# A fourth buffer for the values, reciprocals and spread rows of a head pair, and half the DMA scratch

## The chip, the cores and the metric

The kernel runs on the 8 cores of one Trainium2 chip. Each core works on two of the sixteen sequences and sends nothing to the others. The metric is device time in microseconds of the slowest core: 1298.53 us is the median of three runs, which lie between 1297.21 and 1306.21.

## What is computed

One transformer layer with its norms behind the sublayers, on x of shape 16 x 2048 x 1024 in float32, 16 heads of 64, causal:

```
q, k, v = projections of x
attn    = softmax(q k^T / 8 + causal mask)
x = layernorm(x + (attn v) Wo^T)
xr, xk  = mixes of x with x shifted by one token (mu_r, mu_k)
x = layernorm(x + sigmoid(xr Wr) * (relu(xk Wk)^2 Wv))
```

## The kernel before, in words

**Tiling.** A core's 2 x 2048 tokens are cut into eight spans of 512 tokens, called g (0 to 7). Heads go in eight pairs, t (0 to 7), so that 128 partitions hold the two heads of a pair. Thus there are 64 pairs (g, t) in a core, numbered i = 8 g + t, and they run one after another. Pair i attends to 4 (g mod 4) + 4 blocks of 128 keys, two blocks to a unit; in span 0 a pair has two units only, so pairs follow each other fast there.

**One pair on its way.** For each unit TensorE writes scores (line 563) into one of two PSUM tiles S, ScalarE takes the exponential into the bfloat16 tiles P (677), VectorE masks the diagonal ones (754), and TensorE multiplies P with the values into the one PSUM bank PVb (586) and sums P with a matrix of ones into the one PSUM bank DEN (607). After the last unit of the pair:

- VectorE copies PVb to `u_s[i % NU]` (line 762, step "u"), which frees PVb for pair i + 1; before that it waits until POOL has scaled pair i - NU (`s_scale`, 761).
- VectorE writes the reciprocals of DEN to `rec[i % NU]` (767, step "r"), which frees DEN, waiting first for the spread of pair i - NU (766).
- SyncE spreads the four bands of 32 rows of `rec` over the 128 partitions of `rb[i % NU]` by eight DMAs of 32 KB (968, step "r" of its order), after a wait for the scaling of pair i - NU (963).
- POOL (GpSimd) waits for the eight DMAs (907) and multiplies `u_s` by `rb` into QO (909, step "s"), from which the output projection reads.

TensorE's first value product of pair i + 1 (586) waits for the copy of pair i, and its first DEN product (607) for the reciprocal of pair i. NU is 3. The last pair goes another way, in four quarters on VectorE (step "L", 769 to 775).

**Beside the pairs.** Between these units TensorE works through the dense items (463: projections, feed-forward products; 509: transposes), as matmuls of 32 output rows each where attention runs beside them. Their weights go through a ring of four slots of 1 MB. POOL issues all loads of weights (882 at the start, 893 after it) and of the transposed input (880, 898): 28 + 7 + 96 + 2 = 133 DMAs in the program. SyncE issues the writes of the bfloat16 copies of the weights (952, 958), the loads of x (979), and the stores of y.

**Order.** Each engine follows a string in ORDER, one letter a step, strictly in order. POOL's begins "xxwwsswswss": two loads of input, two of weights, the scalings of pairs 0 and 1, a load of weights, the scaling of pair 2, a load, the scalings of pairs 3 and 4. SyncE's begins "CKllllrrrrr": constants, the six copies of the first weights out to HBM, four loads of x, then the spreads. VectorE's begins "vmmmurmmurmmurmmur": mask, copy and reciprocal by pairs.

Of the kernel before, what the change touches and what calls it, by code (L numbers as in the profile page):

```python
# [27 lines left out]
NP = 6  # L28
NR = 3
NX = 4  # L30
NU = 3

UNITS = [(g, t, j) for g in range(G) for t in range(NPAIR) for j in range(0, 4 * (g % NSP) + 4, 2)]
# [4 lines left out]
def last_unit(g, t):  # L39
    return UNIT_OF[g, t, 4 * (g % NSP) + 2]  # L40
# [219 lines left out]

def build_nc():
    nc = bass.Bass("TRN2", target_bir_lowering=False)

    x_h = nc.dram_tensor("x", [SEQS, T, D], F32, kind="ExternalInput").ap()
    xt_h = nc.dram_tensor("xt", [G, 128, NCH * SPW], F32, kind="ExternalInput").ap()
# [10 lines left out]
    with ctx:  # L277
        def sb(name, shape, dt):
            return ctx.enter_context(nc.sbuf_tensor(name, shape, dt))
# [4 lines left out]
        def sem(name):  # L284
            return ctx.enter_context(nc.semaphore(name))
# [21 lines left out]
        tmp += krelu  # L307
        rec = [sb(f"rec{i}", [128, 256], F32) for i in range(NU)]
        rb = [sb(f"rb{i}", [128, 512], F32) for i in range(NU)]
        mhalf = sb("mhalf", [128, 4], F32)  # L310
        u_s = [sb(f"u_s{i}", [128, 512], F32) for i in range(NU)]
        idf = sb("idf_s", [128, 128], BF16)
# [55 lines left out]
        d_x = [sem(f"d_x{i}") for i in range(8)]  # L368
        d_spread = [sem(f"d_spread{i}") for i in range(NU)]
        d_y = [sem(f"d_y{i}") for i in range(4)]  # L370
# [330 lines left out]
        def vector_program():  # L701
# [33 lines left out]
            for step in built_order("DVE"):  # L735
# [22 lines left out]
                elif step == "u":  # L758
                    ve.wait_ge(s_values, last_unit(i // NPAIR, i % NPAIR) + 1)
                    if i >= NU:  # L760
                        ve.wait_ge(s_scale, i - NU + 1)
                    vector.tensor_copy(out=u_s[i % NU][:], in_=PVb[:]).then_inc(s_pair, 1)  # L762
# [237 lines left out]
def _get_nc():  # L1000
    if "nc" not in _NC_CACHE:
        _NC_CACHE["nc"] = build_nc()
    return _NC_CACHE["nc"]
# [49 lines left out]
```

## Time and profile before

| What | us |
|---|---|
| Runs: median of 3 (lowest, highest) | 1298.53 (1297.21, 1306.21) |
| Profiled execution, device time | 1303.44 |
| Its span on the slowest core (core 1) | 1301.7 |
| Spans of the eight cores | 1286.9 to 1301.7 |
| TensorE busy on core 1 | 1219.5 |

The profile is of one execution; its span goes from the first to the last instruction of a core, and its device time lies 1.7 us above that. The rows name PE for TensorE, DVE for VectorE, ACT for ScalarE, POOL for GpSimd and SPq for SyncE's queue; a number behind L is a line of the kernel; "<-" in a bracket names what ended the idle time. The granted clock is 1.00 at 2.4 GHz and 0.50 at 1.2 GHz.

### The profile page before, as it was taken

How to read it: one execution, taken by the hardware profiler on the slowest of the kernel's cores; microseconds unless marked ns; L12 is line 12 of the kernel's file. 1: busy time of each engine (PE TensorE's matmuls, PEld its weight loads, DVE VectorE, ACT ScalarE, POOL GpSimd, SP SyncE). 2: the span in 40 equal slices, each digit the busy share in tenths (PEclk: the TensorE clock that was granted, in tenths of full speed). 3: DMA queues.
4: the chain of work that ended last, by engine and by line, in shares of the span. 5: the costliest groups of instructions: out<-in, count | busy, mean ns of one | idle time of the engine just before them, and what ended most of it. 6: DMA issues, size and time to landing. Idle time of an engine off the chain costs nothing.

```text
span 1301.7 us, 49153 instructions; the slowest of 8 cores (1286.9 to 1301.7 us)
## 1 busy us (share of the span) xinstructions
PE 1219.5 (94%) x20676; PEld 616.9 (47%) x20676; DVE 661.1 (51%) x949; ACT 731.5 (56%) x966; POOL 358.3 (28%) x477
## 2 busy tenths in 40 slices
PE   5988998999989999999998999989998999889997
PEld 2445554444444444546654454544444444444454
DVE  0023466446672455723666365644658244562796
ACT  1344656666676676754335454656657677367231
POOL 4002114411153111413115311352116311152162
PEclk9998999999999999999999999999999999899999
DMA  9997336774522355234664447352362227432321
GB/s 132 210 267 155 125 99 165 167 199 148 180 78 81 108 194 164 101 115 139 213 218 139 117 151 224 130 143 92 136 211 79 80 78 229 146 139 81 113 85 65
DMA packets 55368, 185.46 MB, mean 142 GB/s; under 512 B 12016, under 2 KB 28144, under 8 KB 39920
## 3 DMA queue, kind: packets, MB, share of 16 engines
q0 software_dynamic: 19152, 117.45, 31.6%
q1 hardware_dynamic: 36000, 64.86, 16.0%
q8 instruction: 168, 2.75, 0.9%
q14 instruction: 48, 0.39, 0.1%
HBM read 157.36 MB, written 31.46 MB: 145 GB/s over the span
## 4 chain that ended last, share of the span: by engine, by line
PE 78%; DMA 8%; DVE 4%; issue 3%; ACT 2%; POOL 2%; SPq 2%; DVEq 0%; ACTq 0%; POOLq 0%
PE DB L463 50%; PE S L563 10%; PE PVb L586 10%; PE DEN L607 4%; DMA rb<-rec 4%; PE S L463 3%; DMA xr<-wv 3%; SPq L968 2%; ACT P L677 1%; PE DB L509 1%; DVE rec L767 1%; DMA x<-x 1%; POOL ring L882 1%; DMA y<-x 1%; DVE xr L815 0%
## 5 line engine op out<-in xcount | busy, mean ns | idle before, releaser
L677 ACT ACTIVATE P<-S 128x1024 bf16<-128x1024 f32 (+3 forms) x640 | 538.3, 899 | 202.3 <-PE S L563 202.1
L463 PE MATMUL DB<-xT,ring 128*32 128x512 bf16 (+1 forms) x3200 | 220.9, 385 | 14.7 <-DMA xT<-xt 12.9
L563 PE MATMUL S<-QO,Kt 64*128 64x512 bf16 (+3 forms) x1280 | 181.3, 352 | 18.8 <-ACT P L677 18.4
L586 PE MATMUL PVb<-P,Vt 128*32 128x512 bf16 (+3 forms) x2560 | 181.7, 359 | 6.6 <-DVE u_s L762 5.2
L909 POOL TENSOR_TENSOR QO<-u_s,rb 128x512 bf16<-128x512 f32 x63 | 81.6, 1295 | 315.7 <-DMA rb<-rec 304.4
L463 PEld LDWEIGHTS DB<-xT,ring 128*32 128x32 bf16 (+1 forms) x3200 | 106.6, 98 | 95.9 <-issue 28.8
L754 DVE TENSOR_TENSOR P<-P,tri_s 128x512 bf16<-128x512 bf16 x128 | 66.4, 520 | 153.8 <-ACT P L677 153.3
L893 POOL DMA_DIRECT2D ring<-wscr x88 | 51.4, 584 | 334.0 <-PE DB L463 314.7
L607 PE MATMUL DEN<-P,ones 128*32 128x256 bf16 (+1 forms) x2244 | 122.1, 271 | 5.4 <-DVE rec L767 4.4
L463 PE MATMUL DB<-ring,QO 128*32 128x512 bf16 (+1 forms) x1816 | 114.9, 387 | 5.2 <-DVE x L782 4.8
L463 PE MATMUL DB<-xk,ring 128*32 128x512 bf16 (+1 forms) x1856 | 114.6, 378 | 0.5 <-DVE xk L810 0.3
L563 PEld LDWEIGHTS S<-QO,Kt 64*128 64x128 bf16 x1280 | 41.7, 94 | 150.9 <-issue 148.9
L767 DVE RECIPROCAL rec<-DEN 128x256 f32<-128x256 f32 x63 | 110.0, 1746 | 0.0
L463 PE MATMUL DB<-ring,xr 128*32 128x512 bf16 x1672 | 106.7, 379 | 0.0
L463 PE MATMUL DB<-ring,kact 128*32 128x512 bf16 x1672 | 105.6, 379 | 0.0
L463 PE MATMUL DB<-ring,xT 128*32 128x512 bf16 (+1 forms) x1344 | 92.8, 380 | 9.6 <-issue 2.7
L762 DVE COPY u_s<-PVb 128x512 f32<-128x512 f32 x63 | 43.2, 686 | 103.1 <-PE DEN L607 92.6
L586 PEld LDWEIGHTS PVb<-P,Vt 128*32 128x32 bf16 x2560 | 44.8, 95 | 105.8 <-issue 97.6
L917 POOL TENSOR_TENSOR kact<-krelu 128x512 bf16<-128x512 f32 (+1 forms) x72 | 69.9, 975 | 90.1 <-ACT krelu L687 75.1
L607 PEld LDWEIGHTS DEN<-P,ones 128*32 128x32 bf16 x2244 | 64.7, 98 | 60.9 <-issue 13.7
L821 DVE SCALAR_TENSOR_TENSOR rbuf<-rbuf,DB 128x512 f32<-128x512 f32 x55 | 37.5, 681 | 88.5 <-PE DB L463 88.5
L463 PEld LDWEIGHTS DB<-ring,QO 128*32 128x32 bf16 (+1 forms) x1816 | 60.7, 98 | 44.6 <-issue 12.1
(127 smaller groups left out, 1291.3 us busy)
## 6 DMA issues: line engine op xcount, KB each, us to landing
ring<-wscr POOLq DMA_DIRECT2D x88, 1024.0 KB, 6.4
rb<-rec SPq DMA_DIRECT2D x504, 32.0 KB, 2.8
x<-x SPq DMA_DIRECT2D x28, 512.0 KB, 10.8
y<-x SPq DMA_DIRECT2D x28, 512.0 KB, 5.7
wscr<-ring SPq DMA_DIRECT2D x12, 1024.0 KB, 8.1
xT<-xt POOLq DMA_DIRECT2D x6, 1024.0 KB, 12.6
ring<-wq POOLq DMA_DIRECT2D x8, 256.0 KB, 20.8
ring<-wk POOLq DMA_DIRECT2D x8, 256.0 KB, 21.3
```

Of the source, the lines that this page charges most:

```text
L463: mi = tensor.matmul(out=out[r:r + w], lhsT=lhs[:, r:r + w], rhs=rhs, start=(cch == 0), stop=(cch == NCH - 1))
L563: mi = tensor.matmul(out=S[k % 2][:, 512 * hh:512 * hh + m], lhsT=Kt[r, T * t + 128 * j:T * t + 128 * j + 128], rhs=QO[g % 2][r, SPW * t + ...
L586: tensor.matmul(out=PVb[r:r + 32, q0:SPW], lhsT=Vt[:, D * j + 128 * t + r:D * j + 128 * t + r + 32], rhs=probs(k)[:, h0:h0 + SPW - q0], st ...
L607: mi = tensor.matmul(out=DEN[r:r + 32, lo - 256 * m:256], lhsT=ones[:], rhs=probs(k)[:, 512 * hh + lo - q0:512 * hh + 256 * m + 256 - q0], ...
L677: scalar.activation(out=probs(k).rearrange("p (h w) -> p h w", w=512)[:, :, 0:m], in_=S[k % 2][:].rearrange("p (h w) -> p h w", w=512)[:, ...
L754: vector.tensor_tensor(out=p4, in0=p4, op=ALU.mult, in1=tri[:].rearrange("p (h w) -> p h w", w=128).to_broadcast([128, 4, 128])).then_inc( ...
L762: vector.tensor_copy(out=u_s[i % NU][:], in_=PVb[:]).then_inc(s_pair, 1)
L767: vector.reciprocal(out=rec[i % NU][:], in_=DEN[:, 0:256]).then_inc(s_recip, 1)
L821: vector.scalar_tensor_tensor(out=rbuf[i % NR], in0=rbuf[i % NR], scalar=1.0, in1=banks[BANK[n]], op0=ALU.add, op1=ALU.mult).then_inc(s_ga ...
L893: gpsimd.dma_start(out=weights(use), in_=src).then_inc(d_ring[slot_of(use)], 16)
L909: gpsimd.tensor_tensor(out=QO[g % 2][:, SPW * t:SPW * t + SPW], in0=u_s[i % NU][:], in1=rb[i % NU][:], op=ALU.mult).then_inc(s_scale, 1)
L917: gpsimd.tensor_tensor(out=kact[:, SPW * kch + 128 * u:SPW * kch + 128 * u + m], in0=src, in1=src, op=ALU.mult).then_inc(s_square, 1)
```

## The change

NU becomes 4: a fourth buffer each of `u_s` (2048 bytes of a partition), `rec` (1024) and `rb` (2048), and a fourth semaphore `d_spread`. All waits that NU enters (761, 766, 771, 963) look one pair further back, and buffers are taken modulo 4.
```
-NU = 3
+NU = 4
...
-    nc = bass.Bass("TRN2", target_bir_lowering=False)
+    nc = bass.Bass("TRN2", target_bir_lowering=False, dynamic_dma_scratch_size=8192)
```

## Rows read from the trace of the kernel before

**Rows 1.** Page of the kernel before, part 1: busy time, share of the span and instructions.

```profile
PE 1219.5 (94%) x20676; PEld 616.9 (47%) x20676; DVE 661.1 (51%) x949; ACT 731.5 (56%) x966; POOL 358.3 (28%) x477
```

**Rows 2.** Waits of TensorE (PE) on core 1, 100 to 120 us: total, times, longest.

```profile
PE PVb L586 <- DVE u_s L762: 5.2, 1, 5.2
PE DEN L607 <- DVE rec L767: 0.7, 1, 0.7
```

**Rows 3.** Line 762 on core 1: what ended VectorE's idle time before it (us, times).

```profile
  POOL QO L909: 10.4, 1
```

**Rows 4.** Timeline of core 1, 76 to 117 us: start, duration, engine, line, operation, count, idle before.

```profile
76.48 0.55 PE L563 MATMUL S<-QO,Kt 64*128 64x512 bf16 x4
...
80.26 0.34 PE L563 MATMUL S<-QO,Kt 64*128 64x256 bf16 x4
...
81.15 0.69 DVE L762 COPY u_s<-PVb 128x512 f32<-128x512 f32 x1 [1.76 <-PE DEN L607]
...
91.66 0.55 PE L563 MATMUL S<-QO,Kt 64*128 64x512 bf16 x4
...
96.72 0.34 PE L563 MATMUL S<-QO,Kt 64*128 64x256 bf16 x4
...
100.03 0.55 PE L563 MATMUL S<-QO,Kt 64*128 64x512 bf16 x4
...
103.63 1.26 POOL L909 TENSOR_TENSOR QO<-u_s,rb 128x512 bf16<-128x512 f32 x1 [18.84 <-DMA rb<-rec]
104.99 0.69 DVE L762 COPY u_s<-PVb 128x512 f32<-128x512 f32 x1 [10.41 <-POOL QO L909]
...
105.82 0.94 PE L586 MATMUL PVb<-P,Vt 128*32 128x512 bf16 x8 [5.24 <-DVE u_s L762]
...
113.13 0.34 PE L563 MATMUL S<-QO,Kt 64*128 64x256 bf16 x4
```

**Rows 5.** Windows of core 1: busy time of each engine, granted clock, DMA share, GB/s.

```profile
95.00:100.00 5.00, 5.00 (x97) 2.79 (x88) 0.00 (x0) 2.04 (x4) 0.00 (x0) 1.00 1.02 270
...
105.00:110.00 5.00, 3.45 (x37) 2.53 (x41) 3.96 (x4) 0.00 (x0) 3.09 (x3) 0.50 0.25 26
```

**Rows 6.** Spans and mean granted clock of two of the eight cores.

```profile
core 1: 1301.7 us, clock 0.980
...
core 4: 1300.5 us, clock 0.984
```

**Rows 7.** Timeline of PE on core 4, the same two score groups.

```profile
102.98 0.55 PE L563 MATMUL S<-QO,Kt 64*128 64x512 bf16 x4
...
112.67 0.34 PE L563 MATMUL S<-QO,Kt 64*128 64x256 bf16 x4
```

**Rows 8.** Waits of SyncE's queue (SPq) on core 1, longest in total.

```profile
SPq L409 <- DVE rec L767: 646.5, 59, 28.9
```

**Rows 9.** DMA issues from 54 to 104 us: count, size, median us to landing.

```profile
x<-x SPq DMA_DIRECT2D x4, 512.0 KB, 33.6
```

**Rows 10.** Core 1, closest later reuse of a buffer; then Wo's first use.

```profile
126.88 1.36 POOL L909 TENSOR_TENSOR QO<-u_s,rb 128x512 bf16<-128x512 f32 x1 [7.72 <-DMA rb<-rec]
```

```profile
133.46 0.69 DVE L762 COPY u_s<-PVb 128x512 f32<-128x512 f32 x1 [0.85 <-PE DEN L607]
```

```profile
159.58 0.69 DVE L782 TENSOR_TENSOR x<-DB,x 128x512 f32<-128x512 f32 x1 [3.92 <-PE DB L463]
```

**Rows 11.** POOL's DMA queue over the whole span: packets, MB, share of 16 engines.

```profile
q0 software_dynamic: 19152, 117.45, 31.6%
```

**Rows 12.** Second of two weight loads in a row; all such loads, us to landing.

```profile
932.74 0.53 POOL L893 DMA_DIRECT2D ring<-wscr  x1 [2.12 <-PE DB L463]
```

```profile
ring<-wscr POOLq DMA_DIRECT2D x88, 1024.0 KB, 6.4
```

**Rows 13.** Instruction queue of the page; PE's waits for issue, 0 to 100 us.

```profile
q8 instruction: 168, 2.75, 0.9%
```

```profile
PE DB L463 <- issue: 4.0, 3, 2.4
```

## The prediction, before the kernel was run

> **What bounds the kernel now.** I read the page first, then the windows, the waits by engine, and the timeline where the waits pointed. TensorE is busy for 1219.5 us of a span of 1301.7 [rows 1, 6]: the kernel is bound by TensorE nearly everywhere, and a change of buffers can only pay where TensorE stands still for want of one, or lose where a new wait reaches it. So the question is not how often buffers are waited for, but which of these waits end at TensorE.
>
> The change touches three waits: the copy of PVb (761), the reciprocal (766) and the spread (963). In the list of what ended VectorE's idle time before the copy, POOL's scaling stands once, with 10.4 us [rows 3]; every other case there is a wait for TensorE itself. In the list of SyncE's queue the spreads' only releaser is the reciprocal, 59 times; the scaling never is [rows 8]. So of 63 pairs exactly one feels that there are three buffers: pair 3.
>
> The timeline shows that one place [rows 4]. POOL scales pair 0 only at 103.63, after 18.84 us of idling for the spread DMAs. VectorE may not overwrite u_s[0] before that, so pair 3's copy comes at 104.99 although its values were done near 97.6 (pair 1's copy starts 81.15 - 80.26 = 0.89 us after the pair's second score group; 96.72 + 0.89 = 97.6). TensorE needs PVb free for pair 4's first value product from 105.82 - 5.24 = 100.58 on, and starts it at 105.82: 5.24 us of standing still. Another 0.7 go before the DEN product, for the reciprocal behind the copy [rows 2]. Why the spread is so late is seen in the DMA issues: four loads of x, put into SyncE's queue ahead of the first spread, need 33.6 us in the median to land [rows 9], behind the six copies of weights. Those transfers stand before the place and are not touched.
>
> The stall costs more than its own length. In the window 95 to 100 us the granted clock is 1.00 (2.4 GHz); in 105 to 110, right after the stall, it is 0.50 (1.2 GHz) [rows 5]. The clock fell behind an idle stretch that the change removes.
>
> **The change part by part.**
>
> *The fourth set of buffers.* I take the price from the distance between the first and second score group of a pair, which holds the same work each time: the value and DEN products and 48 dense matmuls. For pair 1 it is 80.26 - 76.48 = 3.78 us, for pair 3 96.72 - 91.66 = 5.06 (with a pause for issue inside), and for pair 4, with stall and slow clock, 113.13 - 100.03 = 13.10 [rows 4]. What goes is therefore 13.10 - 5.06 = 8.04 at least and 13.10 - 3.78 = 9.32 at most; I take the middle, 8.7 us, since the DMA engines are full only until the spreads have landed (share 1.02 in 95 to 100 us, 0.25 in 105 to 110 [rows 5]). That holds for core 1.
>
> The time is that of the slowest core, however. Core 4's span is 1300.5 against 1301.7, and there the same distance is 112.67 - 102.98 = 9.69 us [rows 6, 7]; it loses 9.69 - 5.06 = 4.6 to 9.69 - 3.78 = 5.9, in the middle 5.3. After the change core 1 stands at 1301.7 - 8.7 = 1293.0 and core 4 at 1300.5 - 5.3 = 1295.2. So the slowest core gets faster by 1301.7 - 1295.2 = 6.5 us, and up to 8.7 in an execution where core 4 isn't near the end.
>
> What is late next: the wait moves to pair 4's copy, which needs the scaling of pair 0, over at 103.63 + 1.26 = 104.89. Without the stall pair 4's second score group comes at 100.03 + 3.78 = 103.8 to 105.1, its copy could start 0.89 later, at 104.7 to 106.0. The new wait is 0.2 us at most on core 1. Behind it on VectorE stands the reciprocal, then the next mask. TensorE needs PVb about 3 us after the copy can start (97.6 to 100.58 for pair 3), and the copy lasts 0.69, so 2.3 us of such a wait are covered. I price it at nothing; if the cover were gone, the whole wait would be TensorE's. Pair 5's copy needs pair 1's scaling, which follows pair 0's at once in POOL's order, and comes a whole pair later than pair 4's. The next tightest reuse is pair 7's copy at 133.46 against pair 4's scaling, over at 126.88 + 1.36 = 128.24: 5.2 us in hand with three buffers already [rows 10]. So nowhere else is there anything to win.
>
> *The two other waits.* The reciprocal's (766) and SyncE's (963) never ended last, except that for pair 3 they stood in the shadow of the copy. SyncE would issue pair 3's eight spreads from about 100 us instead of 107.5. They move the same bytes behind the same queue. Cost nothing, gain nothing beyond the above.
>
> *What TensorE meets when it is early.* A transfer that POOL issues right behind the scalings of pairs 0 and 1, so just after 105 us, doesn't get earlier with TensorE. It is the first half of Wo, and the first result of that item is added at 159.58 [rows 10]: some 40 us of margin, against 9 of lead. What comes later is started by TensorE's own progress and shifts with it. Range of this cost: from 0 to the whole gain, if a transfer ended the lead at once.
>
> *Instructions.* Between 60 and 100 us the DMA engines are full, and TensorE pauses for nothing but issue: 4.0 us in three places up to 100 us [rows 13]. After the change it runs through 100 to 104 as well, where it stood still before. The bounds 3.78 and 5.06 hold this: without and with such a pause. The instruction queue moves 2.75 MB in 168 packets [rows 13], 16.4 KB each. The Trainium skill (Runtime: NRT & Kernel Launch, Instruction fetch mechanics) says that a sequencer refills its instructions in blocks of 16 KiB by DMAs of a queue of its own, which agrees with the packets. By that rule the early TensorE would fetch in the middle of the crowd, and core 1 would come out at 8.0 us rather than 8.7.
>
> *Half the scratch.* POOL issues 133 DMAs, and its queue carried 19152 packets [rows 11]: 144 for each DMA, 9 for each of 16 DMA engines. The most that POOL can have outstanding is at the start: 29 DMAs before its first wait (28 and the input of span 1), so 29 x 9 = 261 packets an engine. The trace has no row for full scratch. Its cost is 0 from below (nothing gets faster with less room), and from above the 81 us of the rival below, if all of it reached TensorE. I take 0, because a load issued 2.7 us behind another, while that one is under way, is issued in 0.53 us [rows 12], so with today's room no issue waits, and half the room is still large against two loads' 18 packets. 
>
> Sum: 6.5 us less than the profiled execution's 1303.44, so 1296.9 for that one. It lies 4.9 above the median of the runs; taken off the median it is 1298.5 - 6.5 = 1292.0.
>
> **The rivals.**
>
> *The wait moves on with the lead (partly given back).* Pair 4's copy now waits for pair 0's scaling. On a core whose TensorE is 3 us earlier against its spreads than core 1, the wait is about 3 us, of which 0.7 pass the cover of 2.3 us, and the reciprocal of 1.75 us behind it stands against the DEN product. For it: the 0.2 us of margin is thin. Against: such cores are the early ones, not the slowest. It would leave 2 to 4.5 of the 6.5 us: 1294 to 1297.
>
> *A later wait swallows all of it.* TensorE is 6 to 9 us early and waits for a transfer not tied to it. Against: the 40 us of margin above, and that no wait for a DMA stands in TensorE's list behind the stall. Time 1298.5, as before.
>
> *POOL waits for room in the halved scratch (slower).* Place: line 893. If the ring no longer took a second load's 18 packets an engine while the first is outstanding, POOL would stand at the second load until the first has landed. Some 22 times two loads are issued less than 6 us apart; the one at 932.74 comes 0.59 + 2.12 = 2.7 us behind the one before. A load lands in 6.4 us in the median [rows 12], so each time POOL would stand 3.7 us longer: 81 us, with scalings and squares behind it. POOL idles far more than this ahead of its loads, so most of it is covered; if a quarter got to TensorE, 20 us: 1292 + 20 = 1312. It decides from the point where the scratch holds fewer than 18 packets an engine, or about where POOL's wait exceeds its own idling. Against: the page's count of packets, 9 for a DMA, makes two loads small against the start's 261. The Trainium skill (Debugging Trainium Hangs) says of too many descriptors for POOL's scratch that the program does not end at all; nothing in this trace comes near.
>
> *More than the sum.* Cores that lean less on one another through shared memory, or a kinder clock elsewhere, take over 13 us off. No row speaks for it.
>
> **How the numbers follow.** Forecast, 1289.2 to 1294 (9.3 to 4.6 off 1298.5): 0.73. Partly given back, 1294 to 1297: 0.13. All swallowed, 1298.5: 0.05. Slower, about 1312: 0.04. More than the sum, under 1285.5: 0.05. Runs of this kernel spread by up to 9 us, and about 1% (13 us) is what a measurement can tell from no change; so the forecast, though a gain, lies within 1%. The range goes from 1286 (the largest gain and 3 us of spread) to 1300 (nothing gained and 1.5 of spread). Faster by over 1%: 0.05. Slower by over 1%: 0.04. Within 1%: the rest, 0.91.
>
> **What would show it.** Right: VectorE's copy has no wait for POOL; pair 3's copy stands near 97.6 us on core 1; pair 4's distance between its score groups is 3.8 to 5.1 us; the granted clock stays 1.00 from 100 to 110 us; POOL's first scaling is still near 103.6; POOL's issues last 0.54 to 0.6 us; the rest of the profile is the same, 6 to 9 us earlier. Wrong: a wait of several us of TensorE for the copy of pair 4 or 5; a new wait of TensorE for a DMA between 110 and 300 us; POOL idle ahead of a load with no releaser, or issues of several us.

## The result, and the profile after

The changed kernel takes 1298.28 us in the median of 19 runs, the kernel before 1303.63 in 19 runs beside them. The ratio is 0.9961, with a 95% interval from 0.9945 to 0.9977: a gain of 5.1 us, small, but its interval lies clear of 1. (The medians take in all executions; in a few, of either kernel, one die showed a lower clock, and these are left out of every ratio and mean here, where the changed kernel's median is 1297.68.) Repeated on another chip the ratio was 0.9948 (0.9930 to 0.9966), 6.8 us.

The slowest core of the profiled execution is now core 0. Its timeline at the place of the stall, to be read beside [rows 4]:

```profile
97.78 0.34 PE L563 MATMUL S<-QO,Kt 64*128 64x256 bf16 x4
98.67 0.69 DVE L762 COPY u_s<-PVb 128x512 f32<-128x512 f32 x1 [3.04 <-PE DEN L607]
...
101.09 0.55 PE L563 MATMUL S<-QO,Kt 64*128 64x512 bf16 x4
...
102.98 1.27 POOL L909 TENSOR_TENSOR QO<-u_s,rb 128x512 bf16<-128x512 f32 x1 [17.95 <-DMA rb<-rec]
...
104.93 0.34 PE L563 MATMUL S<-QO,Kt 64*128 64x256 bf16 x4
...
105.69 0.60 POOL L893 DMA_DIRECT2D ring<-wo  x1
105.89 0.69 DVE L762 COPY u_s<-PVb 128x512 f32<-128x512 f32 x1 [1.35 <-POOL QO L909]
...
107.54 0.60 POOL L893 DMA_DIRECT2D ring<-wo  x1
...
117.75 1.27 POOL L909 TENSOR_TENSOR QO<-u_s,rb 128x512 bf16<-128x512 f32 x1 [9.61 <-DMA rb<-rec]
```

POOL's first scaling is as late as before, 102.98. But pair 3's copy (98.67) no longer waits for it; pair 4's does. That copy could have started at 104.93 + 0.89 = 105.82 and started at 105.89. Worked out in the same way, the copy of pair 4 is late by less than 0.1 us on seven of the eight cores and by 0.97 us on core 2, whose TensorE is early against its spreads. The two score groups of pair 4 are 104.93 - 101.09 = 3.84 us apart, where they were 13.10; over the eight cores the mean went from 12.16 to 4.10, 8.1 us less. The last row is pair 3's scaling, for which POOL waited 9.61 us: on this core the spread lands late, while two loads of Wo are under way. TensorE's waits on core 0 from 90 to 130 us are a single line:

```profile
PE DB L463 <- issue: 3.7, 3, 1.9
```

In this stretch no wait for a copy or a reciprocal is left on any core [rows 2 has both]. The clock stays at its full level (the third number from the end), to be read beside [rows 5]:

```profile
95.00:100.00 5.00, 4.90 (x95) 2.90 (x98) 1.75 (x3) 2.03 (x5) 0.00 (x0) 1.00 1.03 307
100.00:105.00 5.00, 5.00 (x92) 3.26 (x86) 2.27 (x3) 2.92 (x5) 1.80 (x2) 1.00 0.57 116
105.00:110.00 5.00, 5.00 (x100) 3.05 (x104) 2.63 (x3) 3.06 (x6) 3.12 (x4) 1.00 0.48 82
110.00:115.00 5.00, 5.00 (x101) 3.23 (x94) 2.45 (x3) 2.66 (x5) 0.00 (x0) 1.00 1.01 158
115.00:120.00 5.00, 3.08 (x53) 1.61 (x52) 0.61 (x2) 2.21 (x3) 1.27 (x1) 1.00 1.02 213
```

The last two windows show what TensorE meets when it is early: the DMA engines are full (1.01, 1.02) while both halves of Wo load, and in the last one TensorE is busy for 3.08 of 5 us. Such pauses for issue aren't new. From 110 to 130 us they make 1.0 us a core in the mean before, and 1.7 now (1.3 in f1, the second measurement of the changed kernel).

Nor is the stall the only thing that the clock answers to. In f1 on core 3 TensorE paused 3.1 us for issue, and behind it the granted clock was 0.50 as well:

```profile
97.00:100.00 3.00, 3.00 (x29) 1.07 (x21) 0.00 (x0) 0.59 (x1) 0.00 (x0) 0.50 1.02 288
```

POOL's queue carries the same 19152 packets, and each of its loads is issued in the same time as with the full scratch:

```profile
L893 POOL DMA_DIRECT2D ring<-wscr x88: 530/593/639, 78.2 to 1224.3; - x88
```

One of the signs of being wrong does stand in the trace: POOL idle for 21.59 us ahead of a load near 1201 us, with no releaser named. It isn't a want of room. The kernel before idles there too, for 20.78 us until TensorE is done with the slot, f3 with an eighth of the scratch for 20.77, and TensorE has no wait for that load.

One core's row says little, since the cores differ by some 15 us. So here is the start of VectorE's copy of a pair, averaged over the eight cores of a profile, for the kernel before, the changed one and the experiments that follow (us; the last columns are differences):

```
                             pair 2   pair 3   pair 5   pair 7   pair 12    2 to 12   5 to 7
before                         87.6    103.6    119.8    132.2     195.3      107.7     12.4
changed                        87.7     96.2    110.8    124.5     187.6       99.9     13.7
changed, again  (f1)           88.0     98.0    113.1    126.5     189.6      101.6     13.4
scratch alone   (e1)           88.2    105.3    121.5    133.6     196.7      108.5     12.1
copy waits      (e2)           89.4    105.5    120.9    133.8     196.9      107.5     12.9
x late, three   (e3)           89.1     98.3    113.1    128.2     189.7      100.6     15.1
x late, four    (e4)           88.6     96.6    110.8    125.0     188.1       99.5     14.2
x late, four    (g2)           88.0     96.3    110.9    125.8     188.9      100.9     14.9
Wo late, four   (f2)           88.5     97.1    113.7    126.0     189.4      100.9     12.3
scratch of 1 KB (f3)           90.3     99.7    114.4    128.0     191.1      100.8     13.6
both late, four (f4)           88.8     96.9    111.4    123.7     187.9       99.1     12.3
both late, three (g1)          87.7     96.8    112.0    123.3     186.7       99.0     11.3
both late, three (h1)          88.1     97.4    112.1    123.8     187.7       99.6     11.7
copies late     (g3)           84.0     91.2    113.2    126.0     196.5      112.5     12.8
```

The changed kernel is 9.0 us ahead at pair 5, and 7.7 at pairs 7 and 12; in f1 it is 6.7 at pair 5 and 5.7 at pairs 7 and 12. Each row is of one execution, so a difference of a microsecond between two rows may be chance.

### The profile page after: what moved, and what is told of

Its sections match the earlier page's. It is cut to its first block, busy times and chain, and to the rows that moved or that the text cites. A ratio compares the mean times of both kernels' runs of the same rounds, so it can differ in the third digit from the quotient of the medians.

```text
span 1293.9 us, 49138 instructions; the slowest of 8 cores (1275.5 to 1293.9 us)
## 1 busy us (share of the span) xinstructions
PE 1214.7 (94%) x20664; PEld 614.0 (47%) x20676; DVE 659.6 (51%) x949; ACT 731.5 (57%) x966; POOL 354.6 (27%) x477
## 3 DMA queue, kind: packets, MB, share of 16 engines
q0 software_dynamic: 19152, 117.45, 31.4%
## 4 chain that ended last, share of the span: by engine, by line
PE 82%; DVE 5%; issue 4%; DMA 4%; ACT 2%; POOL 2%; SPq 0%; DVEq 0%; ACTq 0%; POOLq 0%
PE DB L463 53%; PE S L563 11%; PE PVb L586 11%; PE DEN L607 4%; DMA xr<-wv 3%; PE S L463 2%; PE DB L509 1%; ACT P L677 1%; DVE rec L767 1%; DMA rb<-rec 1%; DVE xr L815 1%; POOL ring L882 1%; DVE xk L810 1%; DVE x1c L744 0%; ACT rbuf L689 0%
## 5 line engine op out<-in xcount | busy, mean ns | idle before, releaser
L607 PEld LDWEIGHTS DEN<-P,ones 128*32 128x32 bf16 x2244 | 64.9, 99 | 59.2 <-issue 12.1
L821 DVE SCALAR_TENSOR_TENSOR rbuf<-rbuf,DB 128x512 f32<-128x512 f32 x55 | 37.5, 682 | 89.0 <-PE DB L463 89.0
L463 PEld LDWEIGHTS DB<-xk,ring 128*32 128x32 bf16 (+1 forms) x1856 | 59.7, 99 | 42.6 <-issue 8.8
```

What stands on the lines that cost most here:

```text
L463: mi = tensor.matmul(out=out[r:r + w], lhsT=lhs[:, r:r + w], rhs=rhs, start=(cch == 0), stop=(cch == NCH - 1))
L607: mi = tensor.matmul(out=DEN[r:r + 32, lo - 256 * m:256], lhsT=ones[:], rhs=probs(k)[:, 512 * hh + lo - q0:512 * hh + 256 * m + 256 - q0], ...
L821: vector.scalar_tensor_tensor(out=rbuf[i % NR], in0=rbuf[i % NR], scalar=1.0, in1=banks[BANK[n]], op0=ALU.add, op1=ALU.mult).then_inc(s_ga ...
```

## The experiments

**Halves of the change: scratch alone, and four buffers with the old wait.**

```
e1:  NU = 3; dynamic_dma_scratch_size=8192
e2:  as changed, but
-                    if i >= NU:
-                        ve.wait_ge(s_scale, i - NU + 1)
+                    if i >= 3:
+                        ve.wait_ge(s_scale, i - 2)
                     vector.tensor_copy(out=u_s[i % NU][:], in_=PVb[:]).then_inc(s_pair, 1)
```

> Three buffers, scratch halved alone. Theory (the gain is pair 3's wait alone, the scratch costs and gives nothing): ratio to before 1.000 within 0.003; the copy of pair 3 still idles some 10 us for POOL's scaling, and TensorE 3 to 7 us for that copy; POOL's DMA issues last 0.54 to 0.6 us. Rival (half the scratch or the lower tile addresses cost time, and hide part of a larger gain): ratio 1.002 or more, or POOL's issues lengthen. Rival (the addresses give the gain): ratio 0.996.

> Four buffers and half the scratch, but the copy of PVb (line 761) waits for the scaling three pairs back, as before. Theory: the stall is back in full, TensorE waits 3 to 7 us for the copy of pair 3 and its clock falls to 0.50 behind it, ratio to before 1.000 within 0.003, mean of the cores' spans some 8 to 10 us above that of the changed kernel. Rival (part of the gain comes from the reciprocal's or the spread's wait, or from the layout): ratio clearly under 1, 0.998 or less.

Ratios to the kernel before: e1 1.0014 (0.9987 to 1.0040), e2 0.9998 (0.9980 to 1.0016). What ended VectorE's idle time before the copy, in e1 and then in e2, on the slowest core, to be read beside [rows 3]:

```profile
  PE DEN L607: 90.6, 34
  POOL QO L909: 10.8, 1
who waited for it (us, times):
  PE PVb L586: 5.6, 1
```

```profile
  PE DEN L607: 89.9, 36
  POOL QO L909: 10.7, 1
who waited for it (us, times):
  PE PVb L586: 4.4, 1
```

The one long wait and TensorE's stall behind it are back in both. The clock too, in e2 (window after the stall, 0.50 at the third number from the end):

```profile
105.00:110.00 5.00, 2.75 (x30) 1.83 (x34) 3.95 (x4) 0.00 (x0) 3.67 (x4) 0.50 0.08 10
```

So neither the scratch nor the lower addresses nor the other two waits carry the gain: with all of them changed and the copy's wait alone put back, it is gone. The theory holds, and the rivals that gave a part of the gain to something else fall. A cost of the scratch and the addresses isn't excluded by e1 alone (its interval goes up to 1.0040); e2, which has both, limits it to 0.0016.

**Why the spread was late: x behind the spreads.**

```
-        "CKllllrrrrrkrkrr...
+        "CKrrrrllllrkrkrr...
```

> Three buffers and full scratch as before, but SyncE issues the four loads of x of span 0 behind the spreads of pairs 0 to 3 instead of ahead of them. Theory (pair 0's scaling is late because its spread stands in the queue behind 2 MB of x): pair 0's spreads land before 95 us instead of 103, the copy of pair 3 waits for nobody, TensorE's stall goes with three buffers too, ratio to before 0.996 or lower, as low as with the fourth buffer. If fewer transfers between 63 and 100 us also spare TensorE pauses for issue, 0.994. Rival (the spread is late because of the six weight copies, whose last lands near 91 us, or because the DMA engines are full anyway): pair 0's scaling still near 100 us, stall shorter by 3 us at most, ratio 0.998 to 1.000.

> The changed kernel (four buffers, half the scratch) with x loaded behind the spreads of pairs 0 to 3. Theory: the fourth buffer has no wait left to remove, so the time is that of the same order with three buffers, within 0.003. Rival (the fourth buffer pays elsewhere too): lower by 0.003 or more than with three buffers.

Three buffers: 0.9950 (0.9931 to 0.9969). Four: 0.9941 (0.9924 to 0.9958), and once more 0.9926 (0.9900 to 0.9952):

> Four buffers with x behind the spreads of pairs 0 to 3, once more, to see if it beats the changed kernel (0.9941 against 0.9961 and 0.9948 so far). Theory (the stall's time is all there is): 0.994 to 0.996, not to be told from the changed kernel. Rival (2 MB less before 100 us spares TensorE pauses for issue too): 0.993 or less.

POOL in e3, core 2:

```profile
95.58 1.27 POOL L909 TENSOR_TENSOR QO<-u_s,rb 128x512 bf16<-128x512 f32 x1 [9.69 <-DMA rb<-rec]
...
126.55 1.28 POOL L909 TENSOR_TENSOR QO<-u_s,rb 128x512 bf16<-128x512 f32 x1 [8.95 <-DMA rb<-rec]
```

Both theory and rival got a part of it. Pair 0's scaling comes at 94.2 us (mean over the cores) instead of 102.3: the 2 MB of x were worth 8 us of lateness, so my "before 95" was met by little, and what lateness is left stands behind the six copies of weights (g3 below). Most of the stall goes with three buffers, but not, as I expected, all of the wait: on three of the eight cores pair 3's copy still waits for POOL, and on two of these TensorE waits behind it, here on core 7:

```profile
99.02 0.56 PE L586 MATMUL PVb<-P,Vt 128*32 128x512 bf16 x8 [1.32 <-DVE u_s L762]
...
100.68 0.68 PE L607 MATMUL DEN<-P,ones 128*32 128x256 bf16 x8 [1.10 <-DVE rec L767]
```

Pair 4's scaling (126.55 on core 2) comes as late as before, while TensorE is earlier. So pair 7's copy, which needs it with three buffers, waits for POOL on seven cores, but TensorE feels none of these waits. With four buffers TensorE waits for no copy. Whether x late gains over the changed kernel stays open. In the table it doesn't (99.5 and 100.9 against 99.9 and 101.6). The ratios are lower, and the second, 0.9926, is what the rival of g2 forecast (0.993 or less), but its interval takes in the theory's 0.994 too.

**What was given back: the second load of Wo behind pair 4's scaling.**

```
-        "xxwwsswswssss...
+        "xxwwsswssswss...
```

> The changed kernel itself, once more, beside the kernel before on one chip. The mean of the cores' spans fell by about 8 us between the profiles with the stall and those without, the slowest core's time by 5.1 us (interval 3.0 to 7.1). Theory (the slowest core gains what the mean core gains, and the first measurement came out low by its own spread): ratio near 0.994, some 8 us. Rival (the stall held the early cores back and so evened the cores out; the slowest core gains less than the mean): ratio 0.996 again, and the distance from the slowest core to the mean grows by 2 to 3 us.

> The changed kernel with POOL's second load of Wo moved from behind pair 2's scaling to behind pair 4's. Theory (1.3 us of the lead are given back between the copies of pairs 5 and 7, because both halves of Wo now load at once, crowd TensorE's instruction fetch and hold up pair 3's spread): in the mean over the cores the copies of pairs 5 and 7 lie 12.4 us apart as in the kernel before, not 13.7; ratio to the kernel before lower than that of the changed kernel by 0.001, which is less than the runs can tell. Rival (the pauses come from where TensorE's instructions lie, not from the loads): 13.7 us still.

f2's ratio is 0.9957 (0.9940 to 0.9974), f1's 0.9948 on the same chip: no difference in the time. The distance from pair 5's copy to pair 7's is 12.3 us, against 13.4 and 13.7 in the changed kernel and 12.1 to 12.9 in the kernels with the stall, and the pauses for issue from 110 to 130 us fall to 0.4 us a core. With x late the same move takes that distance from 14.2 to 15.1 (e3, e4, g2) down to 11.3 to 12.3 (f4, g1, h1). So the second load of Wo, where it is issued early, costs 1 us or more in that stretch, as the theory said. That it has to run beside the first isn't shown: in e4 the two are issued 3.4 to 11.6 us apart, among the loads of x, and the pauses make 2.1 us a core. In the kernel before, the stall itself had kept them apart, since the second load waits for TensorE; in the changed kernel the two issues are 1.85 us apart, and on core 1 before:

```profile
106.43 0.60 POOL L893 DMA_DIRECT2D ring<-wo  x1
...
115.40 0.60 POOL L893 DMA_DIRECT2D ring<-wo  x1 [7.07 <-PE DB L463]
```

But f2 as a whole gained nothing: from pair 2 to pair 7 it takes 37.5 us, against 36.8 and 38.5 in the changed kernel. It lost time from pair 3 to 5 (16.6 us against 14.6 and 15.1), and the trace shows where. On four cores TensorE was so early against the spreads that pair 4's copy waited for pair 0's scaling, and on three of them longer than TensorE could bear. On core 5 the copy was late by 105.91 - (100.94 + 0.89) = 4.1 us, and TensorE waited 2.0 of them:

```profile
105.91 0.69 DVE L762 COPY u_s<-PVb 128x512 f32<-128x512 f32 x1 [6.72 <-POOL QO L909]
...
106.75 0.82 PE L586 MATMUL PVb<-P,Vt 128*32 128x512 bf16 x8 [1.95 <-DVE u_s L762]
```

With the waits for the reciprocal behind it this cost 1.0 us a core in the mean. Up to there f2 issues everything in the changed kernel's order, so it can befall the changed kernel too: in f1 pair 4's copy was late by 1.95 us on core 5, just within what TensorE can bear. The rival of f1 on the slowest core falls: over the executions that the ratios use, the mean of the eight spans went from 1295.4 to 1288.9 and the slowest from 1303.9 to 1297.7, so it lies 8.5 and 8.8 above the mean. The slowest core gains what all gain.

**How small may the scratch be: 1024 bytes.**

```
-  dynamic_dma_scratch_size=8192
+  dynamic_dma_scratch_size=1024
```

> The changed kernel with 1024 bytes of scratch instead of 8192. So 8192 bytes are far from costing anything. Rival (a short ring slows each load, or its wrapping costs): later loads on line 893 last longer than 0.6 us, ratio up by 0.005 or more.

0.9960 (0.9926 to 0.9994). POOL's start, core 6:

```profile
1.56 0.77 POOL L882 DMA_DIRECT2D ring<-wq  x1 [0.86 <-POOLq L263]
2.34 2.13 POOL L880 DMA_DIRECT2D xT<-xt  x4
4.46 1.06 POOL L882 DMA_DIRECT2D ring<-wq  x2
8.64 0.55 POOL L882 DMA_DIRECT2D ring<-wq  x1 [3.12 <-issue]
10.28 0.54 POOL L882 DMA_DIRECT2D ring<-wk  x1 [1.09 <-issue]
...
44.03 0.55 POOL L898 DMA_DIRECT2D kact<-xt  x1 [0.64 <-issue]
```

Seven DMAs go out at once, POOL stands idle for 3.12 us before the eighth, and the 29th is issued at 44 us, where the changed kernel issues all 29 without a pause, the last at 16.6. The idle time shows between the issues; I had expected longer issues. Behind the start the loads on line 893 are issued in 527 to 644 ns, as ever. Pair 2's copy comes at 90.3 us, 2 us later than in most other rows of the table; the one profile doesn't say if the slower start is why, and the ratio doesn't show it. So the rival of the prediction (POOL waits for room) exists, but only with far less room and only at the start, where POOL has nothing else to do. The halved scratch, with eight times this room, shows no pause there.

**Order in place of the fourth buffer.** Three buffers and the full scratch, with both moves (g1, once more as h1); and four buffers with both (f4).

> Four buffers, x loaded behind the spreads of pairs 0 to 3, the second load of Wo behind pair 4's scaling. Theory: the pauses at 110 to 128 us shrink as with the load alone, nothing else is left of the stall; ratio to the kernel before 0.993, the lowest of all. Rival (nothing is left that the order of DMAs could give here): the same as the changed kernel, within 0.001.

> Three buffers and full scratch, with the two moves of order alone: x behind the spreads of pairs 0 to 3, the second load of Wo behind pair 4's scaling. Theory (the fourth buffer only covered the lateness of a few transfers; with x alone moved, two of eight cores still waited 1.3 to 1.4 us at pair 7, whose buffer is held by pair 4's late spread behind Wo): no wait of TensorE for the copy on any core, pair 4's scaling near 118 us, ratio to the kernel before 0.994 to 0.995, the same as with four buffers within 0.002. Rival (three buffers are short in this order): TensorE waits for a copy on some core, ratio 0.997 or more.

> Three buffers with the two moves of order, once more: 0.9919 (0.9892 to 0.9947) so far, against 0.9961 and 0.9948 for the changed kernel. Theory (the order does what the fourth buffer does, and no more): 0.994 to 0.996, so that the first value was low by its spread. Rival (less crowding around 60 to 130 us is worth 2 to 4 us beyond the stall): 0.993 or less again, and this version beats both.

f4 0.9942 (0.9920 to 0.9965), nearer to the changed kernel's than to the 0.993 of its theory. g1 0.9919 (0.9892 to 0.9947), h1 0.9924 (0.9903 to 0.9945). What ended VectorE's idle time before the copy in g1, on core 1, the slowest, is TensorE alone, and nobody waited for the copy:

```profile
  PE DEN L607: 91.6, 35
who waited for it (us, times):
```

This core flatters the order. On five of the other cores in g1, and on three cores in h1, pair 3's copy waits for POOL; TensorE waits for a copy on none in g1, but for a reciprocal for up to 1.1 us, and in h1 for the copy for 1.5 and 0.8 us on two cores. Three buffers are just enough in this order.

Even so an order does what the fourth buffer does, and with less memory. It beats the kernel before in both measurements, by some 10 us. Against the changed kernel both ratios are lower than both of its own. Both lie below what the theories of g1 and h1 gave (0.994 to 0.996), though their intervals reach it, and h1's is what its rival forecast. If the four measurements are independent, their means, 0.9922 and 0.9955, differ by an estimated 4 us, give or take 3. The medians of the executions that the ratios use say the same, 1295.2 twice against 1297.7 and 1298.8. So the order is probably the faster one; but no chip ran both side by side, and the cause isn't shown: the stretch from pair 2 to pair 12 accounts for 1.5 us (99.0 and 99.6 against 99.9 and 101.6), and the rest I can't place.

**Too much moved: the copies of weights behind the first spread.**

```
-        "CKllllrrrrrkrkrr...     -        "xxwwsswswssss...
+        "CrKrrrllllrkrkrr...     +        "xxswwswssswss...
```

> Four buffers; the first spread goes ahead of the six copies of weights to HBM and three more ahead of the loads of x, and POOL scales pair 0 ahead of its first ring load. Theory (the first spreads are late because they stand behind the copies and x in SyncE's queue): pair 0's scaling near 80 us instead of 103, pair 1's near 100. TensorE was already free of that wait, so the time stays at 0.994 to 0.996. Rival (the copies crowd TensorE's instruction fetch from 60 us on, and moved back they crowd it less): fewer pauses for issue up to 100 us, ratio 0.993 or less. Rival (the copies now delay the first ring loads, or reach TensorE later): ratio 0.997 or more.

1.0005 (0.9977 to 1.0032): all is lost, and the last rival has the number right. POOL, then TensorE's waits from 90 to 170 us, core 4:

```profile
79.21 1.32 POOL L909 TENSOR_TENSOR QO<-u_s,rb 128x512 bf16<-128x512 f32 x1 [17.58 <-DMA rb<-rec]
...
112.05 1.26 POOL L909 TENSOR_TENSOR QO<-u_s,rb 128x512 bf16<-128x512 f32 x1 [18.66 <-DMA rb<-rec]
```

```profile
PE DB L463 <- POOL QO L909: 5.6, 1, 5.6
PE PVb L586 <- DVE u_s L762: 2.4, 1, 2.4
```

Pair 0's scaling is early, but now the spreads of pairs 1 to 3 stand behind the copies, pair 1's until 112 us and not 100 as I expected. Four buffers carry that to pair 5, whose copy waits 9.5 us, and the output projection waits 5.6 us for the scalings that come late in turn; both waits stand on all eight cores. The rival's first place, late ring loads, isn't seen: TensorE waits for none of them from 60 to 170 us. The lateness reached TensorE by the buffers. The crowd of transfers has to pass somewhere.

## Why the prediction was right or wrong

**Which wait bounds.** Right: on the slowest core one of 63 pairs, pair 3, and on all cores the only one whose copy TensorE waited for (pair 7's copy waited 1.75 us on core 5, which TensorE didn't feel); and e2, which puts back this wait alone, takes the gain away.

**Price of the stall.** Right in size: 8.0 to 9.3 us for core 1, from the distance of two score groups. In the mean over the cores that distance fell from 12.16 us to 4.10, between the bounds of 3.78 and 5.06, and in f1 to 4.50. The kernel is 9.0 us ahead at pair 5, in f1 6.7. The clock's part was real: from 100 to 110 us it stays at 1.00 now. How much of the price is the clock's alone no run shows.

**What is late next.** Right for the changed kernel: pair 4's copy is late by less than 0.1 us on seven cores, by 1.0 on core 2 and by 1.95 on one core of f1, and TensorE feels none of it. The rival "the wait moves on with the lead" is right too, where it said it would be, on early cores: in f2 copies late by 3.5, 3.5 and 4.1 us made TensorE wait 1.4, 1.4 and 2.0. So 2.1 us are covered, where the prediction had 2.3.

**What TensorE meets when it is early.** Mis-sized. I priced it at 0, on the margin of the loads' own users, 40 us, which holds. What I missed is what the loads do to others: the second half of Wo is now issued right behind the first, and between pairs 5 and 7 that costs 1.0 to 1.3 us. The bounds "without and with a pause" covered pair 4 alone.

**The slowest core.** The size 6.5 us agrees with 5.1 and 6.8, but by luck. I let core 4 decide, and its distance of 9.69 us is the shortest of the eight, whose mean is 12.16. The slowest core is another one from execution to execution, and it gains what the mean gains. The right sum would have been the mean core's lead less what is given back: 9.0 - 1.3 = 7.7 us in the one profile and 5.7 in f1, around the 5.1 and 6.8 measured.

**The predicted time.** This is the step that failed: "taken off the median it is 1298.5 - 6.5 = 1292.0". The median of three runs lay 5.1 us below that of the 19 whose first three they are, 1303.63, and the profiled execution's 1303.44, which I set aside as high, was the typical one. From 1303.63 to 1292.0 would have been a gain of 11.6 us; 5.1 came. Off 1303.44 the sum gives 1296.9; measured was 1298.28. The remaining 1.4 us are mostly the gain's own size, 6.5 for 5.1 to 5.4. The result lies in the range, in its upper half, for this reason. By its time alone it would even speak for the rival "all swallowed, 1298.5"; the waits show that nothing was swallowed.

**Within 1%.** Right, but "about what a measurement can tell" was too coarse: 19 runs of each kernel told a change of 0.39% to within 0.16 of a per cent.

**The scratch.** Right within what the ratios can tell: 0 in e1 and, with an eighth of the room, in f3 (0.9960 against 0.9961 and 0.9948).

## What to carry to other kernels

A buffer is worth the one wait that reaches the bounding engine, and if that wait is for a transfer that stands behind less urgent ones in a queue, moving those is worth as much and costs no memory; moving too many only carries the lateness on. Price a stall by the distance between two like instructions with and without it, which takes in the clock, on every core and not on the slowest alone, and then look at what starts together because the stall is gone. Where three runs and a profile disagree by as much as the change is worth, forecast the difference, and doubt the base.

## What was not expected of the hardware

Full scratch shows as idle time between POOL's DMA issues, 26.5 us in 21 pauses on line 882 in f3, each issue itself still lasting 0.54 us; and a queue that is never more than seven DMAs deep carried the start's loads with a loss, if any, too small for the ratio to show. And behind a pause of 3.1 us for issue the granted clock stood at 0.50 (f1, core 3), as it did behind the stall.
